# A four-layer graph network on one core: where VectorE's products keep their second operand

### What does this kernel compute?

```python
h = relu(layernorm(x)); x = x + L0(h)      # attention over edges, softmax by target, 4 heads
h = relu(layernorm(x)); x = x + L1(h)      # message = h[dst] @ W_lin + edge_attr_64 @ W_edge, summed by src
h = relu(layernorm(x)); x = x + L2(h)      # message = (h[src] @ pw + pb) * filter(distance), summed by dst; includes "h +"
h = relu(layernorm(x)); x = x + L3(h)      # attention with edge_attr_16, then gelu and layernorm
# x: 12500 x 128, 200000 edges sorted by dst, everything float32
```

### What does the change do?

Some operands of VectorE's operations move from SBUF to PSUM. In the node phases after layers 0, 2 and 3 a bank `own` takes the means, the sums, the softmax shares or denominators, the reciprocal deviation and a copy of layer 3's scale; the table of layer 3 in PSUM is packed three tiles to a bank to make room, and ScalarE evicts it in two instructions. In layer 1 the triangular mask is copied once into a PSUM bank. In layer 2 the product of filter, cutoff and row is written over the filter in its bank, and each bank is added up right behind its four products, before it goes back to TensorE.

```diff
 # node_phase
+        v7 = ph.sb("v7", [P, GT])
+        if post == 1:
+            s7, m7, r7 = (ph.sb(x, [P, GT]) for x in ("s7", "m7", "r7"))
+        else:
+            own = ph.ps("own", [P, 512])
+            s7, m7 = own[:, 0:GT], own[:, 8:8 + GT]
+            r7 = ph.sb("r7", [P, GT]) if post == 3 else own[:, 16:16 + GT]
...
+            mx, den = ph.sb("mx", [P, GT, HEADS]), own[:, 32:32 + GT * HEADS]
+            share = own[:, 64:64 + 2 * GT * HEADS].rearrange("p (n x) -> p n x", n=2)
...
+            den, lns = own[:, 32:32 + GT * HEADS].rearrange("p (t h) -> p t h", h=HEADS), own[:, 64:64 + D]
...
-                    ch.link(v.tensor_tensor(e[:, :, :], e[:, :, :], bc_mid(den[:, :], 2), ALU.mult))
+                    ch.link(v.tensor_tensor(share[:, :, :], e[:, :, :], bc_mid(den[:, :], 2), ALU.mult))
...
-                                    bc_last(e[:, 0, :].rearrange(th, h=HEADS), HDIM), ALU.mult).then_inc(rows_used, 1)
+                                    bc_last(share[:, 0, :].rearrange(th, h=HEADS), HDIM), ALU.mult).then_inc(rows_used, 1)
...
-                                    bc_last(e[:, 1, :], HDIM), ALU.mult).then_inc(fsn_used, 1)
+                                    bc_last(share[:, 1, :], HDIM), ALU.mult).then_inc(fsn_used, 1)
...
-                    ch.link(v.tensor_tensor(s[:, :, :], s[:, :, :], bc_mid(k.lns[:, :], GT), ALU.mult))
+                    ch.link(v.tensor_tensor(s[:, :, :], s[:, :, :], bc_mid(lns[:, :], GT), ALU.mult))
 # edge_phase, layer 2
-                            ins = v.scalar_tensor_tensor(out=rq[:, s, :], in0=ring(wps, q * NB + b, j), scalar=cb[:, s:s + 1], in1=rq[:, s, :],
-                                                         op0=ALU.mult, op1=ALU.mult)
+                            w = ring(wps, q * NB + b, j)
+                            ch.step(v.scalar_tensor_tensor(out=w, in0=w, scalar=cb[:, s:s + 1], in1=rq[:, s, :], op0=ALU.mult, op1=ALU.mult))
+                        v.wait_ge(dve_step, ch.base + ch.n)
+                        for j in range(4):
+                            s = 4 * b + j
+                            prev = before if s == 0 else rq[:, s - 1, :]
+                            ins = v.scalar_tensor_tensor(out=rq[:, s, :], in0=prev, scalar=kb[q][:, s:s + 1], in1=ring(wps, q * NB + b, j),
+                                                         op0=ALU.mult, op1=ALU.add)
                             if j < 3:
-                                ch.step(ins)
+                                ch.link(ins)
                             else:
                                 ins.then_inc(w_used, 1)
...
-                if not (layer == 2 and last_chunk):
+                if layer != 2:
                     add_up(0, JC, q, rq, before, last_chunk)
 # scatter_phase, layer 1
+        earlier = ph.ps("earlier", [P, 512])
...
+            ch.step(v.tensor_copy(earlier[:, 0:P], k.before[:, :]))
...
-                    v.tensor_tensor(dup[:, :, :], same[z][:, :, :], bc_mid(k.before[:, :], 4), ALU.mult).then_inc(dup_ready, 1)
+                    v.tensor_tensor(dup[:, :, :], same[z][:, :, :], bc_mid(earlier[:, 0:P], 4), ALU.mult).then_inc(dup_ready, 1)
```

More of the change, by code:

```diff
@@ L586, in node_phase @@
     NC = {1: 128, 2: 128, 3: 136, None: 0}[pre]
-    ST = {1: 128, 2: 128, 3: 256, None: 0}[pre]
+    in_bank = 3 if pre == 3 else 4
     TW = {1: 132, 2: 128, 3: 136, None: 0}[pre]
@@ L594, in node_phase @@
         N3 = [P, GT, D]
-        s7, m7, v7, r7 = (ph.sb(x, [P, GT]) for x in ("s7", "m7", "v7", "r7"))
+        v7 = ph.sb("v7", [P, GT])
[5 more added lines that the diff above has]
+            r7 = ph.sb("r7", [P, GT]) if post == 3 else own[:, 16:16 + GT]
         y, cen, sq = ph.sb("y", N3), ph.sb("cen", N3), ph.sb("sq", N3)
@@ L607, in node_phase @@
             ex = [ph.sb(f"ex{q}", [P, 2, GT * HEADS]) for q in range(2)]
-            mx, den = ph.sb("mx", [P, GT, HEADS]), ph.sb("den", [P, GT * HEADS])
+            mx, den = ph.sb("mx", [P, GT, HEADS]), own[:, 32:32 + GT * HEADS]
+            share = own[:, 64:64 + 2 * GT * HEADS].rearrange("p (n x) -> p n x", n=2)
             fsn_in = [ph.sem(f"fsn_in{q}") for q in range(2)]
@@ L621, in node_phase @@
             y = [ph.sb(f"yg{q}", N3) for q in range(2)]
-            den = ph.sb("den", [P, GT, HEADS])
+            den, lns = own[:, 32:32 + GT * HEADS].rearrange("p (t h) -> p t h", h=HEADS), own[:, 64:64 + D]
             scaled = [ph.sb(f"scaled{q}", N3) for q in range(2)]
@@ L630, in node_phase @@
             NPC = 1 if pre == 3 else 2
-            psC = [ph.ps(f"psC{q}", [P, 2048 if pre == 3 else 1024]) for q in range(NPC)]
+            psC = [ph.ps(f"psC{q}", [P, 1536 if pre == 3 else 1024]) for q in range(NPC)]
             h_ready, hT_ps, hT_ready, tab_ps, tab_ready = (ph.sem(x) for x in ("h_ready", "hT_ps", "hT_ready", "tab_ps", "tab_ready"))
@@ L825, in result @@
                     v.wait_ge(scale_done, g + 1)
-                    ch.link(v.tensor_tensor(s[:, :, :], s[:, :, :], bc_mid(k.lns[:, :], GT), ALU.mult))
+                    ch.link(v.tensor_tensor(s[:, :, :], s[:, :, :], bc_mid(lns[:, :], GT), ALU.mult))
                     v.tensor_tensor(xg, s[:, :, :], xg, ALU.add).then_inc(x_done, 1)
+                ch.link(v.tensor_copy(lns[:, :], k.lns[:, :]))
                 gated(0)
@@ L887, in table @@
                     act.wait_ge(sent[q], g // 2 * 16 * GT)
-                pc = psC[g % NPC][:, 0:GT * ST].rearrange("p (t c) -> p t c", c=ST)[:, :, 0:NC]
-                act.activation(tab[q][:, :, 0:NC], pc, ACT.Copy).then_inc(tab_ready, 1)
+                if pre == 3:
+                    full = psC[0][:, 0:1024].rearrange("p (b c) -> p b c", c=512)[:, :, 0:3 * NC]
+                    act.activation(tab[q][:, 0:6, :].rearrange("p (b t) c -> p b (t c)", t=3), full, ACT.Copy)
+                    act.activation(tab[q][:, 6, :], psC[0][:, 1024:1024 + NC], ACT.Copy).then_inc(tab_ready, 1)
+                else:
+                    act.activation(tab[q][:, :, 0:NC], psC[g % NPC][:, 0:GT * NC].rearrange("p (t c) -> p t c", c=NC), ACT.Copy).then_inc(tab_ready, 1)
             if post == 3:
@@ L963, in _ @@
                 for t in range(GT):
-                    last = pe.matmul(psC[g % NPC][:, t * ST:t * ST + NC], hT[:, t * P:(t + 1) * P], w[:, 0:NC], start=True, stop=True)
+                    at = t // in_bank * 512 + t % in_bank * NC
+                    last = pe.matmul(psC[g % NPC][:, at:at + NC], hT[:, t * P:(t + 1) * P], w[:, 0:NC], start=True, stop=True)
                 last.then_inc(tab_ps, 1)
@@ L1278, in chunk @@
                             s = 4 * b + j
-                            ins = v.scalar_tensor_tensor(out=rq[:, s, :], in0=ring(wps, q * NB + b, j), scalar=cb[:, s:s + 1], in1=rq[:, s, :],
-                                                         op0=ALU.mult, op1=ALU.mult)
+                            w = ring(wps, q * NB + b, j)
[6 more added lines that the diff above has]
+                                                         op0=ALU.mult, op1=ALU.add)
                             if j < 3:
-                                ch.step(ins)
+                                ch.link(ins)
                             else:
                                 ins.then_inc(w_used, 1)
[L1285 to L1289, removed]
-                if not (layer == 2 and last_chunk):
+                                v.wait_ge(w_used, i * TB + q * NB + b + 1 + NB)
+                            if last_chunk and s == EARLY - 1:
+                                v.sem_inc(begun, 1)
+                if layer != 2:
                     add_up(0, JC, q, rq, before, last_chunk)
@@ L1666, in _ @@
         def _(pe):
-            pe.wait_ge(dve_step, 2)
+            pe.wait_ge(dve_step, 3)
             with pe.Fori(0, TURNS) as i:
```

### What did one profiled run look like?

How to read it: one execution, slowest core, us unless ns; L and a number is a source line. 1 busy time by engine, 2 the same in 40 slices (tenths; PEclk the granted TensorE clock), 3 DMA queues, 4 the chain that set the end, 5 groups by cost and what they waited for, 6 DMA issues and landing times. The chain is left out here.

```text
span 10538.3 us, 101524 instructions
## 1 busy us (share of the span) xinstructions
PE 5441.3 (52%) x26343; PEld 4445.3 (42%) x26343; DVE 5845.6 (55%) x14795; ACT 2255.3 (21%) x4309; POOL 7717.3 (73%) x6982
## 2 busy tenths in 40 slices
PE   6056656554475555555551276667676433333330
PEld 5056656553364444444441243434343333333330
DVE  8078777776564444444441745554554354545555
ACT  2011111112343333333331133333322200000003
POOL 3477777776688888888888077777777677777775
PEclk7577777776555555555555556665656655555555
DMA  9655555554465555555554533434343244444442
GB/s 320 273 191 199 192 191 192 191 175 128 106 110 88 89 89 89 89 88 88 88 88 36 197 119 123 129 121 131 121 129 92 66 113 120 113 120 113 120 113 85
DMA packets 600450, 1376.60 MB, mean 131 GB/s; under 512 B 172454, under 2 KB 429323, under 8 KB 548851
## 3 DMA queue, kind: packets, MB, share of 16 engines
q0 software_dynamic: 400176, 461.91, 24.7%
q1 hardware_dynamic: 191850, 805.43, 21.6%
q10 hardware_dynamic: 8064, 105.98, 2.5%
HBM read 737.57 MB, written 635.23 MB: 130 GB/s over the span
## 5 line engine op out<-in xcount | busy, mean ns | idle before, releaser
L1158 POOL DMA_INDIRECT e_row<-tab,e_sidx x3136 | 2987.9, 953 | 1226.6 <-issue 955.1
L1540 POOL DMA_INDIRECT by_src<-e_sums,e_to x1568 | 2488.2, 1587 | 522.8 <-issue 373.7
L1158 POOL DMA_INDIRECT e_row<-tab0s,e_sidx x1568 | 1507.6, 962 | 486.4 <-issue 477.6
L1203 DVE SCALAR_TENSOR_TENSOR e_row<-e_row,e_kb 128x132 f32<-128x132 f32 (+1 forms) x4536 | 1621.3, 357 | 162.5 <-DVE e_row L1203 0.2
L1409 PE MATMUL e_scp<-wet,e_eft 16*128 16x4 f32 x3136 | 677.5, 349 | 1289.2 <-DMA e_eft<-in_edge_attr_T 1289.2
L1700 PE MATMUL e_sps<-e_f,e_same 128*128 128x128 f32 x3136 | 769.4, 427 | 1110.4 <-issue 1067.9
L1379 PE MATMUL e_eT<-ident,e_row 128*128 128x128 f32 x3136 | 706.8, 311 | 1029.8 <-DMA e_row<-tab0s,e_sidx 619.1
L1409 PEld LDWEIGHTS e_scp<-wet,e_eft 16*128 16x128 f32 x3136 | 672.8, 327 | 1294.1 <-issue 671.2
L1700 PEld LDWEIGHTS e_sps<-e_f,e_same 128*128 128x128 f32 x3136 | 706.9, 330 | 1151.5 <-issue 1094.2
L985 DVE SCALAR_TENSOR_TENSOR e_f<-e_f,e_kb 128x132 f32<-128x132 f32 x3018 | 1077.9, 357 | 109.3
L1379 PEld LDWEIGHTS e_eT<-ident,e_row 128*128 128x128 f32 x3136 | 545.5, 218 | 1033.6 <-issue 934.7
(11 more groups left out here) (309 smaller groups left out, 7709.7 us busy)
## 6 DMA issues: line engine op xcount, KB each, us to landing
rows<-e_row SPq DMA_DIRECT2D x110, 1904.0 KB
e_f<-spread SPq DMA_DIRECT2D x112, 1848.0 KB, 7.7
spread<-zero_rows ACTq DMA_DIRECT2D x56, 1848.0 KB
rows<-e_row SPq DMA_DIRECT2D x55, 1792.0 KB, 6.7
e_attr<-in_edge_attr_T SPq DMA_DIRECT2D x56, 896.0 KB, 11.3
e_row<-tab,e_sidx POOLq DMA_INDIRECT x3136, 2.5
by_src<-zero_rows SPq DMA_DIRECT2D x98, 480.0 KB
n_part<-by_src SPq DMA_DIRECT2D x98, 448.0 KB, 6.3
```

What stands on the lines that cost most here:

```text
L1158: pool.indirect_dma_start(R[q][:, j, 0:GC], None, table, bass.IndirectOffsetOnAxis(ap=sidx[q][:, j:j + 1], axis=0)).then_inc(tail_in[j // ...
L1203: ch.link(v.scalar_tensor_tensor(out=rq[:, j, 0:SUM], in0=prev, scalar=kb[q][:, j:j + 1], in1=rq[:, j, 0:SUM], op0=ALU.mult, op1=ALU.add))
L1540: pool.indirect_dma_start(k.by_src[j % SUMS], bass.IndirectOffsetOnAxis(ap=to[q][:, j:j + 1], axis=0), sums[q][:, j, :], None, compute_op= ...
```

### How fast was the old version?

| | |
|---|---|
| median of 3 runs | 10536.11 us (10534.25 to 10547.55) |
| the profiled execution's own time | 10540.08 us |
| its span | 10538.3 us |
| GpSimd busy | 7717.3 us (73%) |
| VectorE busy | 5845.6 us (55%) |
| TensorE matmuls busy | 5441.3 us (52%) |
| ScalarE busy | 2255.3 us (21%) |

### What was expected?

The prediction took GpSimd's back-to-back indirect DMAs as the bound. Gains of 49 us (layer 1), 14 us (layer 2) and 30 us (node phases), together 93 us, took 10,536 to about 10,443 us, between 10,405 and 10,495.

### What happened to the run time?

Faster: a run takes 1.0% less time than it did.

The changed kernel takes 10425.22 us (median of 4 runs, 10423.26 to 10428.3) against 10539.1 us for the kernel before on the same chip: a ratio of 0.9895, 95% interval 0.988 to 0.9909, which is 113.9 us less. It shows in one place, the length of GpSimd's indirect DMA instructions: GpSimd was busy for 7598.0 us after, 119.3 us less than before.

A forecast was written before the change was run, and what follows sets the result against it.

The forecast's parts named there:

- GpSimd sets the pace, VectorE has slack: Layers 1, 2 and node phases: GpSimd issues indirect DMAs back to back, about 0.3 us apart; VectorE's operations are off the path.
- An operation holds up the issue if it reads two tensors from SBUF: VectorE reading two SBUF tensors holds a path the issue needs: layer 1 scatters take 1.97 us against 1.54 us.
- Layer 1, forecast at 49 us: Layer 1's 1568 scatters: 47 ns each, 74 us; two thirds taken, 49 us, since the fill steps stay.
- Node phases, forecast at 30 us: Node phases' 294 gathers: 152 ns each, 45 us; two thirds of long products lose their second SBUF operand, 30 us.
- Layer 2, forecast at 14 us: Layer 2's 1568 gathers: 953 to 944 ns, 9 ns each, 14 us, all of it taken.
- The way to the other side: Layer 2: later PSUM bank return stretches each of 56 chunks by 3 us, 168 us, ending near 10,610 us; slower 0.05.

### Why the prediction came close, and which terms were off

**The cause.** The kernel is faster because an operation of VectorE that reads two tensors from SBUF holds up an indirect DMA instruction of GpSimd that begins while it runs, GpSimd issues these back to back in most stages, and the change takes one of the two tensors out of SBUF. It is shown part by part: with layer 1's mask alone back in SBUF the kernel took 10489.6 us, 64.3 more than the changed one; with the node phases' small values alone back, 38.3 more; with layer 2's products alone back in the rows, 13.0 more. These make 115.6 us, beside 113.9 us measured for the whole. The largest part is layer 1's mask product, where a scatter fell from 1587 to 1547 ns. The prediction had this mechanism and a gain of 93 us; what it was short by lies in layer 1 (15 us) and the node phases (8 us), both of which gave more than was forecast.

**GpSimd sets the pace, VectorE has slack: right.** VectorE was busy for 5845.6 us before and 5866.3 us after; the time went down while its work went up. GpSimd was busy for 119.3 us less.

**An operation holds up the issue if it reads two tensors from SBUF: right.** It was read from one pair of scatters (1.54 us beside a sum with a PSUM operand, 1.97 us beside the mask product). Exchanging the two operands, so that the one in SBUF was the second, left the time at 10426.8 us: their number in SBUF counts, not their order. The Trainium skill, "SBUF — State Buffer", section "Who interferes with whom", states the same: a VectorE instruction with two SBUF inputs contends with a GpSimd instruction that reads SBUF, one with at most one input there does not, outside the 2-port modes. The trace agrees: a scatter takes up to 2062 ns with the mask in SBUF and up to 1672 ns with it in PSUM, these 1672 ns beside another operation with two operands in SBUF. The same section of the Trainium skill tells of a `tensor_tensor` that did not stall a DMA, and infers that it leaves the making of descriptors the interface that this needs; here the scatters are indirect DMAs, and a `tensor_tensor` stretched them by up to 0.52 us, so for them the measurement decides. That what is held is a path to SBUF, and which step of the issue needs it, no run here shows.

Nor is it the length of VectorE's operation. In the last node phase the product with layer 3's scale held a gather before (1.78 us, first pair) and not after, when one operand stood in PSUM (0.94 us, second pair); the next product, which still reads two tensors from SBUF, stretched the next gather (1.62 us, third pair). In layer 3 a product of 3.89 us with one operand in PSUM leaves a gather alone (0.95 us, last pair), and of the 165 gathers of the changed kernel that begin inside one, none takes over 9 ns beyond the median of 944.

```profile
10437.61 1.08 DVE L826 TENSOR_TENSOR n3None_scaled<-n3None_scaled,lns 128x896 f32<-128x896 f32 x1
10437.73 1.78 POOL L694 DMA_INDIRECT n3None_rg<-rows,end_row  x1 [0.30 <-issue]
```

```profile
10368.50 1.08 DVE L834 TENSOR_TENSOR n3None_scaled<-n3None_scaled,n3None_own 128x896 f32<-128x896 f32 x1
10368.65 0.94 POOL L702 DMA_INDIRECT n3None_rg<-rows,end_row  x1 [0.30 <-issue]
10369.61 1.09 DVE L835 TENSOR_TENSOR X<-n3None_scaled,X 128x896 f32<-128x896 f32 x1
10369.90 1.62 POOL L702 DMA_INDIRECT n3None_rg<-rows,end_row  x1 [0.30 <-issue]
...
9458.26 3.89 DVE L1276 TENSOR_TENSOR e_row<-e_row,e_wx 128x3584 f32<-128x3584 f32 x1 [0.50 <-ACT e_rc L1351]
9459.03 0.95 POOL L1172 DMA_INDIRECT e_row<-tab,e_sidx  x1 [0.30 <-issue]
```

**Layer 1, forecast at 49 us, measured at 64: the mis-sized term.** The prediction gave one third of the 47 ns that a scatter lost to the fill steps (operations of 128x132 that carry the rows of the targets on along the slots), which also read two tensors from SBUF and stay in the changed kernel. The 47 ns themselves are 44, as the median is 1543 ns and not 1540: 69 us over the layer. In the trace before, 55 us of these belong to scatters that begin inside a mask product and only 12 us to scatters that begin inside a fill step, although the fill steps keep VectorE busy for twice as long (536 us against 265 us). After the change 6 us are left, 5 of them in fill steps: fewer scatters are stretched there by over 25 ns, 46 against 131; why, no run shows.

What is lost is what is left of a single operation when an issue begins inside it, less 0.13 us. A scatter beside a fill step in the changed kernel begins with 0.26 us of it left and takes 0.13 us beyond 1.54; one beside half a mask product, both operands in SBUF, begins with 0.36 us left and takes 0.25 us beyond:

```profile
3244.27 0.36 DVE L999 SCALAR_TENSOR_TENSOR e_f<-e_f,e_kb 128x132 f32<-128x132 f32 x1
3244.37 1.67 POOL L1559 DMA_INDIRECT by_src<-e_sums,e_to  x1 [0.30 <-issue]
```

```profile
3136.97 0.42 DVE L1633 TENSOR_TENSOR e_dup<-e_same,e_earlier 128x256 f32<-128x256 f32 x1 [22.07 <-ACT e_same L1674]
3137.03 1.79 POOL L1559 DMA_INDIRECT by_src<-e_sums,e_to  x1 [0.31 <-DMA by_src<-e_sums,e_to]
```

The first gather of the node phase above begins with 0.96 us left and takes 0.84 us beyond its median of 0.94. Of the scatters of layer 1 that are stretched by over 25 ns, the median of what was left less what was lost is 0.126 us, beside whole mask products and beside fill steps (before), and beside halves. That fits an issue whose first 0.13 us run beside the operation and whose rest waits for the operation's end. With the mask product in SBUF but cut into two halves, two thirds of the 64 us came back. Short holds cost little, long ones much; a share by busy time was the wrong measure.

**Node phases, forecast at 30 us, measured at 38.** The sum counted the 294 gathers and left out the 196 scatters of the same phases, 98 ahead of layer 1 and 98 ahead of layer 3. Between the traces the gathers gave 20.3 + 8.8 = 29.1 us, as forecast, and the scatters 6.7 + 6.6 = 13.3 us more (1048 to 980 ns and 1040 to 973 ns); 3.7 us of it went back into idle time ahead of the scatters (60.0 us before, 63.7 after), where they wait for ScalarE's table.

**Layer 2, forecast at 14 us, measured at 13.** The mechanism and the size were right, though the row used mixes this layer's gathers with those of layer 3, which the change does not touch; both averaged 953 ns, so it did no harm. With the products back in the rows, 12 us of stretch again belong to gathers that begin inside one of the sums.

**The way to the other side did not come about.** A bank of filters in PSUM goes back to TensorE only after its four sums, and the prediction's rival was that this would stretch each chunk of layer 2 by 3 us. VectorE's waits for a chunk's rows in layer 2, before and after (us in total, times, longest us):

```profile
DVE e_cb L1272 <- DMA e_row<-tab,e_sidx: 725.2, 55, 34.8
```

```profile
DVE e_cb L1286 <- DMA e_row<-tab,e_sidx: 775.0, 55, 34.9
```

It waits 14.1 us for a chunk's rows on average, 13.2 before: the new handoff cost VectorE no slack on the whole. GpSimd's gathers never waited for it; in the stretch of layer 2 after, all the idle time between them is that of about 0.30 us from one issue to the next.

### What carries over to other kernels?

Where GpSimd issues indirect DMAs back to back, compare the mean of an issue with its median and maximum; if they part, look for long VectorE operations with two operands in SBUF, and put one of the two in PSUM, whichever it is. Where no bank is free, cutting the long operation into shorter ones can give most of it back: here two halves gave back 42.7 of 64.3 us. Count the loss by what is left of an operation when an issue begins inside it, less 0.13 us, not by VectorE's busy time, and count every kind of indirect DMA in the stage. By the same sign some is left in this kernel: layer 0's 1568 gathers, which the change does not touch, average 962 ns against a median of 944, which makes 28 us.

### What did the runs show of the hardware that was not expected?

In layer 2 the mean granted clock of TensorE fell, from 0.62 to 0.54 of the full 2.4 GHz, over 1800 us each (stretches 6000 to 7800 us before and 5920 to 7720 us after; us, busy us of PE, PEld, DVE, ACT, POOL, granted clock, DMA share, GB/s):

```profile
6000.00:7800.00 1800.00, 1221.73 (x3831) 705.85 (x3831) 923.70 (x2893) 545.03 (x567) 1314.26 (x1379) 0.62 0.40 125
```

```profile
5920.00:7720.00 1800.00, 1443.12 (x3871) 810.80 (x3870) 947.62 (x2939) 548.75 (x570) 1313.81 (x1393) 0.54 0.39 126
```

About the same number of matmuls so kept TensorE busy for 221 us longer, nearer the lower level of 1.2 GHz. It comes with the new order and not with the place of the operands: with layer 2's products back in SBUF and the order kept, the clock of that stretch was 0.54 as well. Before, TensorE stood still for long stretches until VectorE gave a bank of the ring back, as here:

```profile
6704.91 0.58 PE L1434 MATMUL e_wps<-fb,ones_bf 3*128 3x512 bf16 x1 [18.26 <-DVE e_row L1279]
```

In layer 2 there were 28 pauses of over 14 us ahead of filter matmuls before, and 9 after. That the pauses are what kept the clock up is not shown. The lower clock cost nothing, since GpSimd's gathers set the pace there.
